# Three sum tables and four read-back buffers, a software-pipelined first graph layer, and a row mean taken as a column, in a graph network block

### What does this kernel compute?

```python
# third block: weighted sum over edges, two linear layers, batch norm over nodes
msgs = edge_vals[:, None] * x[edge_col]
agg = jax.ops.segment_sum(msgs, edge_row, num_segments=n)
h = (1.0 + eps[0]) * x + agg
h = _bn_relu(h @ W1 + b1, g1, be1)      # mean and variance over the 3125 nodes
h = _bn_relu(h @ W2 + b2, g2, be2)
# fourth block: the head of it
logits = jnp.mean(x, axis=1) @ Wr + br  # x: layernorm of the rows, shape (1, 3125, 256)
routing_weights = jax.nn.softmax(logits, axis=-1)
...
top_w, top_i = jax.lax.top_k(rw_tok, 2)  # then both experts on every row, layernorm, sum
```

### What does the change do?

1. Items go to three tables in turn in place of four. An item waits for the landing of the item three before it; the tables are cleared and read back as three; DVE adds two partial sums in place of three.
2. The read-back has four sets of buffers in place of two, and a semaphore for each chunk.
3. First layer: PE turns chunk i+1 after the second of chunk i's four groups, ACT copies it to a second buffer; the groups go over five PSUM banks. Second layer: over eight banks, each group waiting for its own bank. Loops are unrolled; the table of the square root is loaded ahead.
4. The mean of the normalised rows is a column: PE multiplies each tile of X (as weights, in two halves of 128 features) by the column of 1/std, and the sum of mean/std over all rows is subtracted. The scales are computed in two groups, of 15 and 10 tiles, the first right after the statistics of chunk 2. Five tiles are normalised before the router, twenty after the pair of experts is chosen. The loads of two rows of vectors no longer wait for the normalisation.

```diff
-TABLES = BATCH
+TABLES = 3
+H_BANKS = (5, 8)
+MEANS = ((0, 3 * TC), (3 * TC, NT))
-        part_sums = [of[:, 0:(TABLES - 1) * TC * D].rearrange("p (u t c) -> p u t c", u=TABLES - 1, t=TC) for of in (ht, R3)]
+        each = (TABLES - 1) * TC * D
+        part_sums = [of[:, j * each:(j + 1) * each].rearrange("p (u t c) -> p u t c", u=TABLES - 1, t=TC)
+                     for of in (ht, R3) for j in range(2)]
+        SUMS = len(part_sums)
+        gxt = [xt, w1s[:, :, :].rearrange("p k n -> p (k n)")[:, 0:KD * CW].rearrange("p (k c) -> p k c", k=KD)]
+        def h_bank(j, n):
+            return PS[:, 3 + n % H_BANKS[j] if j == 0 else n % H_BANKS[j], 0:HALF]
...
             for c in range(NC):
-                if c >= 2:
-                    sp.wait_ge(s["table_added"], c - 1)
+                if c >= SUMS:
+                    sp.wait_ge(s["table_added"], c - SUMS + 1)
...
-            sp.wait_ge(s["norm_done"], 2 * NT)
             sp.dma_start(rows[:, GAM, :], on_all(f1_gamma)).then_inc(s["expert_b2_in"], 16)
...
                 for u in range(BATCH):
-                    if b >= 1:
-                        pool.wait_ge(added[u], b * 16)
+                    i = b * BATCH + u
+                    if i >= TABLES:
+                        pool.wait_ge(added[i % TABLES], i // TABLES * 16)
...
+            act.preload_act_table(ACT.Sqrt)
+            turned(0, "xt_read", "xt_ready", gxt[0])
             for i in range(NC):
-                turned(i, "xt_read", "xt_ready", xt, (s["h1_done"], i * 4 + FREE))
                 for g in range(4):
...
+                    if g == 2 and i < NC - 1:
+                        turned(i + 1, "xt_read", "xt_ready", gxt[(i + 1) % 2], (s["h1_done"], i * 4) if i else None)
+                    keep_h1(i * 4 + g)
...
-            std()
+            for lo, hi in MEANS:
+                std(lo, hi)
...
+            def layer(j, n, done, kept, of):
+                g = n % 4
+                m, half = g // 2, g % 2
+                if n >= H_BANKS[j]:
+                    pe.wait_ge(s[kept], n - H_BANKS[j] + 1)
+                for k in range(KD):
+                    mm = pe.matmul(h_bank(j, n), gw[:, j, k, m * P:(m + 1) * P], of(k, half), start=(k == 0), stop=(k == KD - 1))
+                mm.then_inc(s[done], 1)
+            turn_sums(0)
+            for i in range(NC):
                 pe.wait_ge(s["xt_ready"], i + 1)
+                for g in range(4):
+                    if g == 2 and i < NC - 1:
+                        turn_sums(i + 1)
+                    layer(0, i * 4 + g, "h1_done", "h1_kept", lambda k, half: gxt[i % 2][:, k, half * HALF:(half + 1) * HALF])
...
-            pe.matmul(PS[0:1, 7, 0:D], ones[:, 0:1], XN[:, 0, :], start=True, stop=False)
-            with pe.Fori(1, NT - 1) as t:
-                pe.wait_ge(s["norm_done"], t + (NT + 1))
-                pe.matmul(PS[0:1, 7, 0:D], ones[:, 0:1], XN[:, ds(t, 1), :], start=False, stop=False)
...
+            for n, (lo, hi) in enumerate(MEANS):
+                pe.wait_ge(s["rstd_ready"], n + 1)
+                for t in range(lo, hi):
+                    w = P if t < NT - 1 else TAIL
+                    for k in range(KD):
+                        mm = pe.matmul(PS[:, 6 + k, 0:1], X[0:w, t, k * P:(k + 1) * P], rstd[0:w, t:t + 1],
+                                       start=(t == 0), stop=(t == NT - 1))
+            mm.then_inc(s["mean_done"], 1)
+            pe.wait_ge(s["drop_ready"], 2)
+            pe.matmul(PS[:, 3, 0:1], ones[:, :], drop[:, 0:1], start=True, stop=False)
+            pe.matmul(PS[:, 3, 0:1], ones[0:TAIL, :], drop[0:TAIL, 1:2], start=False, stop=True).then_inc(s["dropped_done"], 1)
...
             def turn_f(i):
+                pe.wait_ge(s["norm_done"], NT + (i + 1) * TC)
...
                 for u in range(TC):
                     stats(tile(X), c * TC + u)
-            scales()
-            apply(tile(X), tile(XN))
+                for lo, hi in MEANS:
+                    if hi == (c + 1) * TC:
+                        scales(lo, hi)
+                        v.sem_inc(s["rstd_ready"], 1)
+            link(v.tensor_tensor(t1[:, :], mean[:, :], rstd[:, :], ALU.mult))
+            v.tensor_reduce(drop[:, 0:1], t1[:, 0:NT - 1], AX.X, ALU.add).then_inc(s["drop_ready"], 1)
+            v.tensor_copy(drop[:, 1:2], t1[:, NT - 1:NT]).then_inc(s["drop_ready"], 1)
+            apply(tile(X), tile(XN), 0, TC)
+            v.wait_ge(s["dropped_done"], 1)
+            link(v.tensor_copy(dropped[:, :], PS[:, 3, 0:1]))
             v.wait_ge(s["mean_done"], 1)
-            v.tensor_scalar(mrow[:, :], PS[0:1, 7, 0:D], 1.0 / N, None, ALU.mult).then_inc(s["mrow_ready"], 1)
-            v.wait_ge(s["mcol_done"], 1)
-            v.tensor_copy(mcol[:, :], PS[:, 6, 0:KD]).then_inc(s["mcol_ready"], 1)
+            v.tensor_scalar(mcol[:, :], PS[:, 6:8, 0], dropped[:, 0:1], 1.0 / N, ALU.subtract,
+                            ALU.mult).then_inc(s["mcol_ready"], 1)
...
             softmax(3, 7, 8, 9, 2).then_inc(s["pairw_ready"], 1)
+            apply(tile(X), tile(XN), TC, NT)
             v.wait_ge(s["wb_done"], 1)
```

More of the change, by code:

```diff
@@ L163, in build @@
         spare_row = sb("spare_row", [P, 1])
-        table_of = sb("table_of", [P, BATCH])
+        table_of = sb("table_of", [P, 2 * TABLES])
         st = sb("st", [P, NT, 6])
@@ L200, in build @@
         r1 = sb("r1", [1, 8])
-        mrow = sb("mrow", [1, D])
+        drop = sb("drop", [P, 2])
+        dropped = sb("dropped", [P, 1])
         mcol = sb("mcol", [P, KD])
@@ L337, in build @@
             hid_done hid_kept y_done y_kept h1_done h1_kept h2_done h2_kept h1n_ready h2n_ready
-            bnv_ready bnstd_ready bn_ready back_done back_added mean_done mrow_ready mcol_done
+            rstd_ready drop_ready dropped_done bnv_ready bnstd_ready bn_ready back_done back_added mean_done
             mcol_ready logit_done rexp_in rexp_out pair_ready pairw_ready wb_done expert_w1_in
@@ L344, in build, with landed @@
         gathered = [sem(f"gathered{j}") for j in range(RING)]
-        sums_in = [sem(f"sums_in{h}") for h in range(2)]
+        sums_in = [sem(f"sums_in{c}") for c in range(NC)]
         added = [sem(f"added{u}") for u in range(TABLES)]
         block = ctx.enter_context(nc.Block())
+        def landed(eng, b, u):
+            i = b * BATCH + u
+            eng.wait_ge(added[i % TABLES], (i // TABLES + 1) * 16)
         def nodes(ap):
@@ L443, in _ @@
             for u in range(TABLES):
-                sp.wait_ge(added[u], 16 * NBATCH)
+                sp.wait_ge(added[u], 16 * ((ITEMS - 1 - u) // TABLES + 1))
             for c in range(NC):
-                if c >= 2:
-                    sp.wait_ge(s["table_added"], c - 1)
+                if c >= SUMS:
+                    sp.wait_ge(s["table_added"], c - SUMS + 1)
                 for u in range(TABLES):
-                    dest = Z[:, c * TC:(c + 1) * TC, :] if u == 0 else part_sums[c % 2][:, u - 1, :, :]
-                    sp.dma_start(dest, nodes(sum1[u * ROWS + c * CW:u * ROWS + (c + 1) * CW, :])).then_inc(sums_in[c % 2], 16)
-            sp.wait_ge(s["norm_done"], 2 * NT)
+                    dest = Z[:, c * TC:(c + 1) * TC, :] if u == 0 else part_sums[c % SUMS][:, u - 1, :, :]
+                    sp.dma_start(dest, nodes(sum1[u * ROWS + c * CW:u * ROWS + (c + 1) * CW, :])).then_inc(sums_in[c], 16)
             sp.dma_start(rows[:, GAM, :], on_all(f1_gamma)).then_inc(s["expert_b2_in"], 16)
@@ L509, in _ @@
                       allow_small_or_imprecise_dtypes=True).then_inc(s["const_set"], 1)
-            pool.iota(table_of[:, :], pattern=[[ROWS, BATCH]], base=0, channel_multiplier=0,
+            pool.iota(table_of[:, :], pattern=[[0, 2], [ROWS, TABLES]], base=0, channel_multiplier=0,
                       allow_small_or_imprecise_dtypes=True).then_inc(s["const_set"], 1)
@@ L570, in _ @@
                     pool.indirect_dma_start(sum1, bass.IndirectOffsetOnAxis(ap=rowid[b % RING][:, u:u + 1], axis=0),
-                                            M[b % 2][:, u, :], None, compute_op=ALU.add).then_inc(added[u], 16)
+                                            M[b % 2][:, u, :], None, compute_op=ALU.add).then_inc(added[i % TABLES], 16)
         @block.scalar
@@ L597, in turned @@
                                ACT.Copy).then_inc(s[ready], 1)
-            for q in ("h1_kept", "h2_kept"):
-                act.sem_inc(s[q], FREE)
             std()
@@ L769, in _ @@
                     if b >= 2:
-                        act.wait_ge(added[u], (b - 1) * 16)
-                        act.wait_ge(added[u + 1], (b - 1) * 16)
+                        landed(act, b - 2, u)
+                        landed(act, b - 2, u + 1)
                     act.wait_ge(s["summed"], b * 2 + (u // 2 + 1))
@@ L776, in _, with keep_h1 @@
                     f_norm(c)
+            act.preload_act_table(ACT.Sqrt)
             act.wait_ge(s["gw_in"], 16 * 8)
+            def keep_h1(n):
+                i, g = n // 4, n % 4
```

(73 more changed lines are left out.)

### What does the profiler show before the change?

How to read it: one execution, slowest core, us unless ns; L and a number is a source line. 1 busy time by engine, 2 the same in 40 slices (tenths; PEclk the granted TensorE clock), 3 DMA queues, 4 the chain that set the end, 5 groups by cost and what they waited for, 6 DMA issues and landing times.

```text
span 1863.4 us, 27140 instructions
## 1 busy us (share of the span) xinstructions
PE 1425.5 (76%) x6803; PEld 1161.5 (62%) x6803; DVE 1057.0 (57%) x4188; ACT 713.2 (38%) x2068; POOL 1072.9 (58%) x865
## 2 busy tenths in 40 slices
PE   2587788888888668987887887878766617579995
PEld 2466677677766546766666676767655515438874
DVE  6656887878888756555445445545444426540116
ACT  0355667475664731323322422332222204522231
POOL 1177777777777401888888888888888840000000
PEclk9878868787787769998999999999788858879998
DMA  5544444444444200666666666666666674020002
GB/s 149 151 130 125 139 127 127 125 138 128 125 127 125 82 1 6 72 71 71 72 71 71 71 71 72 72 71 71 72 71 71 72 184 135 0 57 1 1 0 69
DMA packets 129153, 158.15 MB, mean 85 GB/s; under 512 B 19277, under 2 KB 113747, under 8 KB 129012
## 3 DMA queue, kind: packets, MB, share of 16 engines
q0 software_dynamic: 80192, 111.01, 38.5%
q1 hardware_dynamic: 48820, 45.49, 7.8%
HBM read 79.85 MB, written 76.59 MB: 84 GB/s over the span
## 4 chain that ended last, share of the span: by engine, by line
issue 35%; PE 29%; DVE 17%; DMA 7%; POOL 5%; ACT 3%; DVEq 2%; SPq 1%; POOLq 0%; ACTq 0%
PE PS L972 9%; DVE R L1435 5%; PE PS L1135 4%; PE PS L1145 4%; DMA sum<-R,rowid 3%; POOL sum L570 3%; PE PS L1076 3%; DVE ht L1561 2%; PE PS L986 1%; PE PS L927 1%; DMA ht<-htab,gat 1%; PE PS L1065 1%; POOL ht L555 1%; PE PS L998 1%; DMA X<-in_x_dram 1%
## 5 line engine op out<-in xcount | busy, mean ns | idle before, releaser
L570 POOL DMA_INDIRECT sum<-R,rowid x416 | 647.0, 1555 | 234.1 <-issue 121.4
L555 POOL DMA_INDIRECT ht<-htab,gat x416 | 412.4, 991 | 147.3 <-issue 107.0
L1065 PE MATMUL PS<-XN,R 128*128 x832 | 245.3, 446 | 169.2 <-ACT R L762 169.2
L972 PE MATMUL PS<-ht,R 128*128 128x260 f32 x832 | 284.3, 501 | 54.8 <-DVE ht L1561 54.3
L773 ACT ACTIVATE R<-PS 128x512 f32<-128x512 f32 x208 | 124.2, 597 | 523.8 <-DMA sum<-R,rowid 502.7
L1065 PEld LDWEIGHTS PS<-XN,R 128*128 128x128 f32 x832 | 172.9, 217 | 226.0 <-issue 199.9
L1589 DVE TENSOR_TENSOR xc<-PS,key 128x512 f32<-128x512 f32 x104 | 71.9, 691 | 355.3 <-PE PS L1016 355.1
L972 PEld LDWEIGHTS PS<-ht,R 128*128 128x128 f32 x832 | 196.9, 249 | 111.3 <-DVE ht L1561 73.9
L689 ACT ACTIVATE ht<-ht 128x64 f32<-128x64 f32 x832 | 209.9, 334 | 3.4
L1435 DVE TENSOR_TENSOR R<-PS,R 128x260 f32 x416 | 177.4, 426 | 32.3 <-PE PS L972 17.4
L927 PEld LDWEIGHTS PS<-qn,R 128*128 128x128 f32 x832 | 126.6, 223 | 17.1 <-issue 9.1
(11 more groups left out here) (298 smaller groups left out, 1958.6 us busy)
## 6 DMA issues: line engine op xcount, KB each, us to landing
sum<-zero SPq DMA_DIRECT2D x26, 512.0 KB
R<-sum SPq DMA_DIRECT2D x11, 640.0 KB, 7.6
ht<-htab,gat POOLq DMA_INDIRECT x416
sum<-R,rowid POOLq DMA_INDIRECT x416, 3.8
ht<-sum SPq DMA_DIRECT2D x9, 640.0 KB, 7.5
htab<-R SPq DMA_DIRECT2D x5, 650.0 KB, 7.7
X<-in_x_dram SPq DMA_DIRECT2D x1, 3072.0 KB
out_dram<-X SPq DMA_DIRECT2D x1, 2560.0 KB
```

Of the source, the lines that this page charges most:

```text
L555: pool.indirect_dma_start(G[j][:, u, :], None, htab, bass.IndirectOffsetOnAxis(ap=gat[j][:, u:u + 1], axis=0)).then_inc(gathered[j], 16)
L570: pool.indirect_dma_start(sum1, bass.IndirectOffsetOnAxis(ap=rowid[b % RING][:, u:u + 1], axis=0), M[b % 2][:, u, :], None, compute_op=ALU ...
L972: pe.matmul(PS[:, 4 + u, 0:MSG], edge_node[j][:, u, :], G[j][:, u, :], start=True, stop=True).then_inc(s["tile_summed"], 1)
L1065: mm = pe.matmul(sum_slot(u), node_src[h][:, u, :], XN[:, ds(t[u], 1), :], start=True, stop=True)
```

### How long did it take before?

| What | us |
|---|---|
| time, median of 3 runs (1863.36 to 1863.99) | 1863.56 |
| the profiled execution's own time | 1865.14 |
| its span in the profile | 1863.4 |
| PE busy, share of the span | 1425.5 (76%) |
| POOL busy | 1072.9 (58%) |
| DVE busy | 1057.0 (57%) |
| mean granted TensorE clock, of full speed | 0.865 |
| of it in 740 to 1100 us and 1100 to 1512 us (scatter into the tables) | 0.96, 0.87 |
| of it in 1512 to 1575 us (read-back, first layer) | 0.77 |
| of it in 1575 to 1594 and 1594 to 1608 us (second layer) | 0.82, 1.00 |
| of it in 1608 to 1630 and 1630 to 1660 us (adding back; mean and router) | 0.70, 0.73 |
| of it in 1660 to 1863 us (experts, output) | 0.95 |

### What was predicted before the run?

The prediction took POOL to pace the scatter and one DMA-DVE-PE-ACT chain to bound the rest: 2.1 + 0.5 + 1.5 + 5 + 3 + 0.5 + 6 = 18.6 us, less about 1 for the scatter, giving 1846 us, between 1838 and 1853.

### What happened to the run time?

The edit saved 0.62% of the run time.

| What | us |
|---|---|
| time before, median of 4 runs (1863.36 to 1865.77) | 1863.78 |
| time after, median of 4 runs (1851.44 to 1854.20) | 1852.30 |
| ratio after to before, 95% interval | 0.9938 (0.9920 to 0.9955) |
| the profiled execution's own time after | 1853.04 |
| its span in the profile after | 1851.3 |

The account below looks back on a forecast made before the run.

Parts of the forecast that it names:

- 6 us for the mean as a column: From first scale to mean column: 8 to 13 us left of 19, saving 4 to 9 net of second scales, 6 taken.
- First layer and second layer, 5 and 3 us: Graph layers: four of five ACT copies run beside the last two groups, saving 5; eight banks remove four keep waits, 3.
- last half microsecond: Chain behind the scatter: the table load and shorter hand-overs give about 0.5 us.
- Read-back, issue and add, 4.1 us: First chunk after the scatter: three quarters of the read-back saves 2.1 us, one issue fewer 0.5, one add fewer 1.5.
- The twenty tiles normalised late, at no cost: After the mean: the twenty late tiles fit beside the expert loads and the first chunk's matmuls.
- The scatter, 0 to 3 us lost: Scatter, paced by POOL alone: three tables give an item 5.6 us to land, so pace holds, 0 to 3 us lost.
- The rival in which every landing comes too late: Scatter: landings at 5.5 us plus 0.3 issue, 5.8 against 5.6; some 35 us lost, 1880 us; chance of slower 0.06.

### Why was the prediction right, and which term of it was wrong?

The measured time, 1852.3 us, lies in the range at its slow end, and the kernel became faster, as forecast. Of the 17.6 us forecast 11.5 came; the sum hides one term that failed outright and two that were too small. That the time fell into the range is partly luck: the two graph layers gave 4.5 us more than their terms, which made up for most of the 5.6 that the mean did not give.

**The main cause.** The gain comes from the two graph layers and the read-back in front of them: from the landing of the last scatter item to ACT's last keep of the second layer the kernel took 90.2 us before and 74.3 after, 15.9 us less. Two parts of the change make it, and the first layer needs both. With four tables put back (and, for lack of room, two sets of buffers in place of four, which with three tables cost the first layer 1.3 us) the new order of the layers waited for DRAM three times (8.6, 8.9 and 10.0 us) in place of once, the stretch from the landing to the end of the first layer was 57.7 us in place of 45.4, and the kernel took 1860.9 us. With the old order put back and three tables kept that stretch was 51.6 us, the second layer 4.0 us longer, and the kernel took 1862.6 us. The forecast added the two up as terms of their own; the runs show that neither gains much alone, 2.9 us of the median for the order with four tables and 1.8 for three tables with the old order. Together they leave PE as the limit: it needs 5.4 us a chunk, and a chunk's three tables need 5.8 us from DRAM at 337 GB/s, which the first chunks, read ahead, make up for; four tables need 7.8.

**The step that failed: 6 us for the mean as a column.** In the column form each instruction loads a new weight of 128 columns, 100 such swaps in all. The forecast counted 40 of them left after the last scales, at 0.11 us each or double that at the lower clock, with the earlier 60 hidden behind DVE's work on the last two chunks. The mean saved 0.4 us: 41.35 us from the second layer's last keep to the mean column before, 40.96 after. With the old mean put back in the changed kernel it was 40.99 us, and the time 1852.3 us, that of the change. All 100 swaps ran at a granted clock of 0.50, 0.216 us each, one after another; the second set of scales was there at 1620.1 us, some 8 us after the mean began, when only about 37 of the first 60 were done, so PE's backlog and not DVE set the end. From the end of DVE's last statistics to the mean column it took 16.7 us, where the forecast had 8 to 13 in place of 19; 1.04 of them are the two small matmul pairs that sum mean/std, which the forecast left out. The forecast priced the lower clock per swap but let the first group be hidden in either case. That the one-column form was the cost was shown by exchanging the operands: with the tile of 256 columns moving and the column of 1/std as weight, in the same two groups, the sum took 12.64 us in place of 21.58, the mean column came 8.3 us earlier, and the kernel took 1844.8 us, faster than the change. That the clock was the cost, and not the load as such, was shown by extra matmuls in front: 32 swaps at 0.97 of full speed took 0.1125 us each, the 69 after the clock fell 0.213.

The Trainium skill, "TensorE: Matmul & The Clock Gate", section "LDWEIGHTS (loading the stationary operand)", gives the time of a weight load as its columns over 1.2, in nanoseconds, which makes an estimate of 107 for 128 columns. The 0.1125 us at the higher clock agrees with it; at the lower clock the runs here show twice that, and the measurement decides.

**First layer and second layer, 5 and 3 us: right mechanism, too small.** They saved 7.4 and 5.1 us. A chunk's copy was 1.25 us of the 7.0 from turn to turn, but 1.6 us went: the hand-overs between PE and ACT on both sides of the copy, and the start of each group after a pause (16 instructions took 4.57 us after a wait and 4.31 in a stream), went with it; another 1.0 us came in the first chunk's groups, which had taken 7.27. In the second layer the same 0.26 a chunk came on top of ACT's keep and its hand-over. The forecast's last half microsecond, for the table load taken out of the chain, came to 0.1: the load of 1.28 us is off the chain, and DVE's 1.15 us of statistics stands there in its place.

**Read-back, issue and add, 4.1 us: nearly right.** They saved 3.4 us; the load of the first chunk took 1.3 us less in place of 2.1.

**The twenty tiles normalised late, at no cost: right.** The first expert matmul came 12.6 us after the mean column, 13.3 before.

**The scatter, 0 to 3 us lost: right for the scatter itself.** It became 1.7 us longer. The rival in which every landing comes too late did not occur: items landed after a median of 3.8 us as before and at the longest 5.2, against the 5.6 us that three items take.

**What was not forecast, and stays open.** The scatter began 2.6 us later in the profile after. In the two traces with four tables it began at 736.8 and 740.0 us, in the six with three tables at 742.1 to 747.7, and the stage of gathers ahead of it took 538 to 540 us and 541 to 543. Each is a single execution of kernels whose times spread by some 10 us, and no run shows what in the change would act in that stage. But the medians speak against chance alone: from the last landing to the end the changed kernel is 16.3 us shorter than the one before and 11.7 shorter than with four tables, and its median is only 11.5 and 8.6 us lower. Where three tables stay, that stretch tells the difference of the medians within 1.1 us in four runs of five. So three tables probably cost 3 to 5 us ahead of the landing, 1.7 of them in the scatter; where the rest goes was not settled.

### What carries over to other kernels?

Price a PE stretch at the clock that the trace grants in that place, and let the lower clock act on every instruction of it, also on those meant to be hidden: a backlog moves the whole end. When a sum can be laid out with either operand as the weight, compare the loads and the moved columns of both layouts; here 50 instructions that move 256 columns took 9 us less than 100 that load 128 columns and move one. Before work is overlapped, ask which resource limits next: the pipelined layer gained in full only because a quarter of the bytes that fed it went away in the same change.

### What was not expected of the hardware?

- Under 100 weight loads with one-column matmuls, back to back for 21.6 us, the granted clock stayed at 0.50, with PE and its weight load busy for 21.50 of 21.50 us in the records; entered at the higher clock, the same loop ran the first 32 at 0.97 and the rest at 0.50. Under matmuls of 256 columns, 50 of them in 12.64 us, it rose from 0.50 to 0.87 and 1.00. In the column mean a busy share of 100% went with half the full clock.
- A load of 128 columns with a one-column matmul takes 0.1125 us at a clock of 0.97 and 0.213 to 0.216 at 0.50.
- The read-back of the tables moved 336 to 337 GB/s with the DMA engines full (a share of 1.05 to 1.06), with three tables and four sets of buffers as with four tables and two; with three tables and two sets it was 325 GB/s at a share of 1.00, from 1526 to 1556 us.
